# Attention scores with two query halves in one product, and the halves added on VectorE

## What was changed

The scores of a head were three products of 128 columns each. Now `k_hi` meets `q_hi` and `q_lo`, which lie side by side, in one product of 256 columns, and `k_lo` meets `q_hi` in one of 128 columns that adds to the first half. VectorE adds the two halves from PSUM into `th` in SBUF, and the tanh reads `th` instead of the bank. TensorE does the scores before the transposes of the output (`on`), and ScalarE does tanh and exp before its copy of the transposed output. VectorE's sum stands behind the residual add and before the low half of the transposed output. In the layer norm two semaphores are merged into one.

```diff
-            dve.tensor_scalar(nmean[:, slot, :], mv[:, slot, :, 0], -1.0, None, ALU.mult).then_inc(mean_done, 1)
+            dve.tensor_scalar(nmean[:, slot, :], mv[:, slot, :, 0], -1.0, None, ALU.mult).then_inc(var_done, 1)
...
-            pool.wait_ge(var_done, k + 1)
+            pool.wait_ge(var_done, 2 * k + 2)
             pool.tensor_tensor(rstd[:, slot, :], rstd[:, slot, :], expo[:, 0:2], ALU.pow).then_inc(rstd_done, 1)
-            pool.wait_ge(mean_done, k + 1)
...
                         last.then_inc(wo_done, 1)
+                    if mid:
+                        pe.wait_ge(qkT_hi, s)
+                        pe.wait_ge(qkT_lo, s)
+                        wait(pe, s_sum, s - 1)
+                        for h in range(HG):
+                            k_of, at = slice((HG + h) * T, (HG + h + 1) * T), 2 * h * T
+                            pe.matmul(S_[:, at:at + 2 * T], qkT[:, 0, k_of], qkT[:, :, h * T:(h + 1) * T],
+                                      start=True, stop=False)
+                            last = pe.matmul(S_[:, at:at + T], qkT[:, 1, k_of], qkT[:, 0, h * T:(h + 1) * T],
+                                             start=False, stop=True)
+                        last.then_inc(s_done, 1)
                     if back:
...
                             last = pe.transpose(OT_[:, h * T:(h + 1) * T], on[:, h * DH:(h + 1) * DH], ident[:, :])
                         last.then_inc(ot_done, 1)
-                    if mid:
-                        pe.wait_ge(qkT_hi, s)
-                        pe.wait_ge(qkT_lo, s)
-                        wait(pe, th_done, 2 * s - 2)
-                        for h in range(HG):
-                            for n, (a, w) in enumerate(TERMS):
-                                last = pe.matmul(S_[:, h * T:(h + 1) * T], qkT[:, a, (HG + h) * T:(HG + h + 1) * T],
-                                                 qkT[:, w, h * T:(h + 1) * T], start=n == 0, stop=n == 2)
-                        last.then_inc(s_done, 1)
...
-                    if back:
-                        act.wait_ge(ot_done, s - 1)
-                        act.activation(oT[:, 0, :, :], heads(OT_[:, 0:256]), ACT.Copy).then_inc(oT_hi, 1)
                     if mid:
-                        act.wait_ge(s_done, s)
+                        act.wait_ge(s_sum, s)
                         act.wait_ge(rms_done, s)
                         for h in range(HG):
-                            act.activation(th[:, h * T:(h + 1) * T], S_[:, h * T:(h + 1) * T], ACT.Tanh,
+                            act.activation(th[:, h * T:(h + 1) * T], th[:, h * T:(h + 1) * T], ACT.Tanh,
                                            scale=rk[:, 1 - par, h:h + 1]).then_inc(th_done, 1)
                         act.wait_ge(th_done, 2 * s)
                         wait(act, p_lo, s - 1)
                         act.activation(ex, th, ACT.Exp, scale=CAP).then_inc(ex_done, 1)
+                    if back:
+                        act.wait_ge(ot_done, s - 1)
+                        act.activation(oT[:, 0, :, :], heads(OT_[:, 0:256]), ACT.Copy).then_inc(oT_hi, 1)
...
                         dve.tensor_tensor(xres[:, bb, :], xres[:, bb, :], Y_[:, :], ALU.add).then_inc(acc_done, 1)
+                    if mid:
+                        dve.wait_ge(s_done, s)
+                        wait(dve, ex_done, s - 1)
+                        dve.reduce_sum(heads(th), S_[:, :].rearrange("p (h a n) -> p h n a", h=HG, a=2), AX.X)\
+                            .then_inc(s_sum, 1)
                     if back:
                         dve.wait_ge(oT_hi, s - 1)
                         dve.tensor_tensor(oT[:, 1, :, :], heads(OT_[:, 0:256]), oT[:, 0, :, :].bitcast(F32),
```

More of the change, by code:

```diff
@@ L134, in build @@
         stats_done, aggr_done, rstd_done, ln_done = sem("stats_done"), sem("aggr_done"), sem("rstd_done"), sem("ln_done")
-        var_done, mean_done, nm_done = sem("var_done"), sem("mean_done"), sem("nm_done")
+        var_done, nm_done, s_sum = sem("var_done"), sem("nm_done"), sem("s_sum")
         xg_zero = sem("xg_zero")
```

## The computation

```python
def _L0_attn_ref(x, wq, wk, wv, wo, q_norm_w, k_norm_w, rope_cos, rope_sin):
    N_HEADS, D_HEAD = (16, 128)
    LOGIT_SOFTCAP = 50.0
    ...
    q = (x @ wq.T).reshape(Bx, Tx, N_HEADS, D_HEAD).transpose(0, 2, 1, 3)
    ...                                   # k and v likewise
    q = rmsnorm(q, q_norm_w)
    k = rmsnorm(k, k_norm_w)
    q = apply_rope(q, rope_cos, rope_sin)
    k = apply_rope(k, rope_cos, rope_sin)
    scores = jnp.einsum('bhtd,bhsd->bhts', q, k) * scale
    scores = LOGIT_SOFTCAP * jnp.tanh(scores / LOGIT_SOFTCAP)
    scores = jnp.where(mask[None, None], -jnp.inf, scores)
    attn = jax.nn.softmax(scores, axis=-1)
    out = jnp.einsum('bhts,bhsd->bhtd', attn, v)
    out = out.transpose(0, 2, 1, 3).reshape(Bx, Tx, N_HEADS * D_HEAD)
    return out @ wo.T
```

## Where the time went without the edit

| | us |
|---|---|
| median of 3 runs | 2099.22 (2093.59 to 2102.29) |
| the profiled execution, time | 2095.28 |
| its span in the profile | 2093.2 |
| TensorE (PE) busy | 1996.2 (95%) |
| VectorE (DVE) busy | 1078.9 (52%) |
| ScalarE (ACT) busy | 935.5 (45%) |
| GpSimd (POOL) busy | 1033.4 (49%) |

### Its profile

One profiled execution on the slowest core, in us unless ns is written; L12 is line 12 of the kernel. 1 busy time (PEld: TensorE's weight loads), 2 busy tenths in 40 slices (PEclk: granted clock), 3 DMA queues, 4 the chain that ended last, 5 costly groups with the idle time before them and its releaser, 6 DMA issues.

```text
span 2093.2 us, 41494 instructions
## 1 busy us (share of the span) xinstructions
PE 1996.2 (95%) x12136; PEld 1802.4 (86%) x12137; DVE 1078.9 (52%) x2358; ACT 935.5 (45%) x2119; POOL 1033.4 (49%) x1077
## 2 busy tenths in 40 slices
PE   2999999999999999999988999899999999999998
PEld 2888888888888888888867899899999999999997
DVE  5555545555666767777666646433333333333332
ACT  5455545554565657556556411233333333332332
POOL 3444434443344554444457403766634333388885
PEclk9999999999999999999998999999999999999999
DMA  8877767777877687875625335767644343499899
GB/s 309 299 253 249 251 218 247 252 249 243 298 277 266 244 314 253 297 245 199 213 83 196 111 100 176 268 211 238 213 134 145 119 129 123 125 216 216 194 214 242
DMA packets 189239, 451.52 MB, mean 216 GB/s; under 512 B 21696, under 2 KB 21952, under 8 KB 189120
## 3 DMA queue, kind: packets, MB, share of 16 engines
q1 hardware_dynamic: 135648, 339.73, 47.6%
q0 software_dynamic: 21504, 51.13, 10.4%
q10 hardware_dynamic: 31968, 59.12, 8.7%
HBM read 276.41 MB, written 173.48 MB: 215 GB/s over the span
## 4 chain that ended last, share of the span: by engine, by line
PE 84%; POOL 4%; ACT 3%; issue 3%; DMA 2%; DVE 2%; SPq 0%; ACTq 0%; POOLq 0%
PE bank L1208 21%; PE bank L1082 14%; PE bank L1218 11%; PE bank L1126 7%; PE bank L1100 7%; PE bank L178 5%; PE bank L728 5%; PE bank L1147 3%; PE bank L1112 3%; PE bank L738 3%; PE bank L745 2%; PE bank L1139 1%; POOL ex L1428 1%; POOL rr L1414 1%; DMA raw<-in_weights 1%
## 5 line engine op out<-in xcount | busy, mean ns | idle before, releaser
L1208 PE MATMUL bank<-w_hi,xT 128*128 x1776 | 473.7, 329 | 2.2 <-DVE xT L1645 2.1
L1082 PE MATMUL bank<-w_hi,xT 128*128 128x512 f32 x1024 | 352.3, 405 | 14.7 <-DMA xT<-xT_att 10.0
L1414 POOL TENSOR_TENSOR rr<-rr,expo 128x4 f32<-128x4 f32 x128 | 128.9, 1007 | 411.5 <-DVE rr L1533 411.5
L1208 PEld LDWEIGHTS bank<-w_hi,xT 128*128 128x128 f32 x1776 | 316.1, 189 | 10.1 <-issue 5.3
L755 DVE TENSOR_TENSOR hT<-bank,hT 128x384 fp32r<-128x384 f32 x143 | 79.6, 557 | 470.0 <-ACT hT L752 470.0
L1208 PE MATMUL bank<-w_lo,xT 128*128 x888 | 286.4, 323 | 0.0
L1082 PEld LDWEIGHTS bank<-w_hi,xT 128*128 128x128 f32 x1024 | 196.4, 192 | 54.9 <-issue 15.2
L1218 PE MATMUL bank<-w_hi,hT 128*128 x666 | 228.7, 397 | 2.2 <-DVE hT L755 2.2
L752 ACT ACTIVATE hT<-bank 128x384 fp32r<-128x384 f32 x143 | 70.1, 491 | 328.3 <-PE bank L745 325.8
L1100 PE MATMUL bank<-w_hi,xT 128*128 128x256 f32 x1024 | 213.8, 292 | 0.0
L1082 PE MATMUL bank<-w_lo,xT 128*128 128x512 f32 x512 | 202.9, 396 | 0.0
(11 more groups left out here) (230 smaller groups left out, 4467.2 us busy)
## 6 DMA issues: line engine op xcount, KB each, us to landing
xT<-xT_att SPq DMA_DIRECT2D x128, 512.0 KB, 4.4
w_hi<-w_split SPq DMA_DIRECT2D x64, 512.0 KB, 6.4
w_lo<-w_split SPq DMA_DIRECT2D x64, 512.0 KB, 7.5
xg<-blank SPq DMA_DIRECT2D x111, 264.0 KB, 4.3
yg<-blank SPq DMA_DIRECT2D x111, 256.0 KB, 4.8
raw<-in_weights SPq DMA_DIRECT2D x88, 272.0 KB, 3.1
w_split<-w_hi SPq DMA_DIRECT2D x64, 272.0 KB, 3.3
w_split<-w_lo SPq DMA_DIRECT2D x64, 272.0 KB, 3.5
```

The costliest lines, as they stand in the source:

```text
L1082: last = pe.matmul(bank[par][:, :], xT[:, par, a, c * P:(c + 1) * P], w_hl[w][:, fw, c * 512:(c + 1) * 512], start=n == 0, stop=n == 11)
L1208: last = pe.matmul(out_[:, 0:I], xT[:, par, a, c * P:(c + 1) * P], flat(w_hl[w])[:, bass.ds(at + (c * 2 * I + half_ * I), I)], start=n == ...
L1414: pool.tensor_tensor(rr[:, :], rr[:, :], expo[:, :], ALU.pow).then_inc(pw_done, 1)
```

## Timing with the edit

New time over old: 1.0034, so close to no change.

With the change the kernel took 2105.34 us (median of 27 runs, 2098.77 to 2113.4), the kernel before, beside it, 2097.57 us (27 runs): a ratio of 1.0034, 95% interval 1.0025 to 1.0044. It is slower by about 7 us, where 30 us were forecast. The small sum hides two opposite parts.

A forecast was written before the change was run, and what follows sets the result against it. TensorE bounded attention before; with the change a loop through ScalarE and VectorE was to become longer than its period. First half near -5 us, second +35 us: 2099 + 30 = 2129 us, range 2085 to 2165.

The forecast's parts named there:

- second half: Attention steps with recurrence work: tanh 1.05 us later minus 0.25 us slack, partly absorbed, +0.55 us in each of 64 steps, +35 us.
- strongest rival: Attention stage: the loop has more slack than read, TensorE stays the limit, about 25 us kept, 2074 us; faster by over 0.5%: 0.18.
- The step at 606 us: Second-half attention step: residual add 606.03 to 606.71, sum ends near 607.4, tanh near 607.45 instead of 606.40, about 1.05 us later.
- first half: Earlier attention steps, where the add is not late: tanh about 0.5 us later, total near -5 us.
- the slack of 0.66 us a step: ScalarE's slack before the square, first half: 27.2 us over 41 steps; absorbs the tanh's delay but hardly TensorE's earlier arrival too.
- the products' 14 us: First half of attention: gain from four score products instead of six, some 0.22 us a step; most expected given back.
- credited 5: First half of attention: net gain near 5 us, after most of its 14 us is given back.
- 0.25 of slack: Slack per step in the second half of attention, 11.4 us over 45 steps, subtracted from the tanh's 1.05 us delay.
- The strongest way to the other side: Attention stage: ScalarE no longer waits for the transposed output before tanh; TensorE stays the limit, about 25 us kept, 2074 us.
- the part that it gave 0.65: Whole kernel: slower by over 0.5%, chance 0.65; within 0.5% had 0.17, faster by over 0.5% 0.18.

## Review

### Why the forecast had the right side and the wrong size

**The main cause.** The changed kernel is 7 us slower because two things nearly cancel. TensorE's four score products in place of six, with the scores ahead of the transposes of the output, gain: with VectorE's sum left out the kernel took 2063.5 us against 2099.1 before. The tanh's wait for VectorE's sum loses: with a reduction of nearly the same length at the same place, for which the tanh did not wait, the kernel took 2066.0 us, against 2105.3 us for the changed one. So the work of the sum costs at most a few us, and the wait some 39 us, of which at most 8 may be the tanh's own longer time when it reads SBUF (395 against 363 ns). It costs almost only in the steps with the recurrence (547.0 us for 63 steps with the wait, 509.7 without), and next to nothing in the first 64 (475.1 and 473.1). Part of the cost comes through the clock: in those 63 steps TensorE's granted clock was at its lower level for 20.5 us in the changed kernel and for 3.4 without the wait, which at half speed is at most 9 us.

**Why the wait costs there.** Rotation, residual add, sum, tanh, exp, mask, copy of the probabilities, square, its sums and the power of the next step form a loop through VectorE, ScalarE and GpSimd. In the first 64 steps it is just about as long as TensorE's period of 7.4 us (the slack left before the square is 0.08 us a step), and costs next to nothing. Recurrence work on ScalarE lengthens it: a round at 798 us took 9.6 us, of which 1.24 was a load of the function table and 0.96 an exponential of the recurrence. That the loop is the cause was tested from both sides. With the sum ahead of the residual add, and nothing else altered, the kernel took 2084.1 us, 21 us less: about half of the 39 us is the add that VectorE's order put between rotation and sum. TensorE's clock was at its lower level as long there (20.5 us), so it has no part in the 21. With the transposed output and its copy put back ahead of the scores and the tanh, which lengthens the loop, it took 2130.2 us, 25 us more; this side is less clean, since in the steps with the recurrence the mask became longer as well (1031 against 767 ns).

**The step that failed: the sum has a term for what delays the tanh and none for what the new order gives it.** The forecast let the tanh start 1.05 us later in the second half and 0.5 us later in the first. Measured is the mean time from the start of a step's rotation to the start of the next tanh (us, from the timelines):

| kernel | 100 to 420 us | 470 to 830 us |
|---|---|---|
| before | 1.60 | 1.41 |
| without the sum | 1.17 | 0.89 |
| changed | 1.94 | 1.91 |

The sum does delay the tanh by about 1 us in the second half (0.89 to 1.91), as forecast. But fewer products and the scores ahead of the transposes bring it 0.4 to 0.5 us forward in both halves, so that against the kernel before it starts only 0.50 and 0.34 us later. The forecast named this only as its strongest rival and put it at nothing in the sum. The step at 606 us, from which it read 1.05, is also not a usual one: the tanh starts 0.90 us after the rotation there, near the least of that stretch (0.88), where the mean is 1.41.

**What this did to the first half.** The forecast said that the slack of 0.66 us a step before the square absorbs the delay but hardly the earlier arrival of TensorE, so that most of the products' 14 us is given back. That was wrong. Nothing of note was given back. The slack before the square went from 27.2 us in 41 steps to 3.3 us in 43, from 0.66 to 0.08 us a step: it was used up and not exceeded. The period fell from 7.62 to 7.44 us, by 0.18 of the 0.22 us forecast for the products. With the new form in the steps without recurrence alone the kernel took 2079.0 us, 20 us (12 to 25) less than before. The forecast credited 5. With transposes and copy back in their old places these steps took 489.6 us instead of 475.1, so the order is what kept the gain.

**What it did to the second half.** The forecast was 1.05 us later minus 0.25 of slack, partly absorbed, +0.55 us in each of 64 steps, +35 us: right in kind, too large. It is +20.5 us in 63 steps, 0.33 us each. The loss by the wait alone is as large as forecast: 547.0 - 509.7 = 37.3 us, 0.59 a step. What was missing is the gain against which it stands: with the sum left out these steps took 511.1 us instead of 526.5, 0.24 us less each. How much of that is products, order or the shorter mask is not told apart. The two misses, 9 us and 14.5 us by the traces, are the 24 us between the forecast of 2129 us and the 2105.3 measured.

**A part of the loop got shorter, which the forecast did not see.** It took GpSimd's mask at 1.09 us as given. In the kernel before, from 540 to 1060 us, the mask took 1187 ns on average, in the changed one 767. The timeline of the kernel before, and then the mask of the changed one:

```profile
806.53 1.47 DVE L670 TENSOR_TENSOR qS<-qS,dE 128x1024 f32<-128x1024 f32 x1
806.92 1.67 POOL L1428 TENSOR_TENSOR ex<-ex,mask 128x256 f32<-128x256 f32 x1
...
808.62 0.42 ACT L1301 ACTIVATE pT<-ex 128x256 fp32r<-128x256 f32 x1 [1.78 <-POOL ex L1428]
```

```profile
802.12 0.73 POOL L1429 TENSOR_TENSOR ex<-ex,mask 128x256 f32<-128x256 f32 x1 [0.60 <-ACT ex L1295]
```

Before, the mask began while VectorE ran a recurrence operation with two SBUF inputs, and took 1.67 us; ScalarE's wait up to 808.62 shows that the length is real. In the changed kernel VectorE waits for the copy of the output behind the exp, so its recurrence work starts after the mask. With that work put behind the mask in the kernel before, the mask fell to 734 ns, which shows the overlap as the cause. The Trainium skill, "SBUF — State Buffer", section "Who interferes with whom", says that a VectorE instruction with two SBUF inputs contends with a GpSimd instruction that reads SBUF; the trace agrees, with 1.67 us against 0.73. What the shorter mask saves in time stays open: that run was slower, 2122.9 us, and VectorE stood idle for 125.9 us before the low half of the probabilities, 60.4 before.

**The strongest way to the other side** (TensorE stays the limit and 25 us are kept, 2074 us) is what the steps without recurrence did, and for the reason it gave: ScalarE no longer waits for the transposed output before the tanh. The whole kernel did it once the tanh did not wait for the sum (2066.0 us). The range, 2085 to 2165 us, held the time, and the sign was right, but the time is 0.34% above the one before: that lies within 0.5%, which the forecast gave 0.17, and not in the part that it gave 0.65.

### What to carry to other kernels

Price an instruction that goes between two others by the loop that it joins, and that loop by stage: here the same 0.68 us was nearly free where the loop had 0.66 us of slack, and cost 0.59 us a step where the recurrence's work shared it. Price a new order too, also where it only comes along: together with the fewer products it brought the tanh 0.4 to 0.5 us forward in each step. Read a delay from the mean over a stretch and not from one step. When a wait is put on an in-order engine, look at what stands ahead of it in the engine's own list; exchanging the sum with the residual add was worth 21 us. And count a gain on the other engine also in the stage where the loss occurs: periods vary from step to step, and not all are set by the same loop.

### What was not expected of the hardware

The mask of 128x256 on GpSimd took 1.67 us instead of 0.73 beside a two-input VectorE operation, on average 1187 against 767 ns in the steps with the recurrence. And the granted clock of TensorE, 1.00 in the windows of before from 660 to 960 us, is 0.98 in those of the changed kernel, where TensorE's busy share is 93 to 94 instead of 96%. Between 660 and 970 us it fell to the lower level (1.2 GHz) four times there, for 3.4 us each and once in eleven steps, each time within 2 us after TensorE had ended a wait of 2.3 to 2.5 us before the products of the probabilities and v. Without the tanh's wait for the sum the waits at the same place took 1.6 us, and the clock stayed at its full level through these steps. What that costs was not measured apart.
